# The exponential of the last clip's gating on GpSimd instead of ScalarE

### What does this kernel compute?

```python
logits = xf @ gate_w + gate_b
probs = jax.nn.softmax(logits, axis=-1)
top2_vals, top2_idx = jax.lax.top_k(probs, 2)
cw = zeros((N, E)).at[arange(N)[:, None], top2_idx].add(top2_vals)
for w1, bb1, w2, bb2, we in experts:      # we: that expert's column of cw
    h = gelu(xf @ w1 + bb1)               # the exact Gelu
    acc += we[:, None] * (h @ w2 + bb2)
```

### Which lines change?

ScalarE's entry for the last clip's exponential goes, and one is put at the end of GpSimd's list. There a tensor of the constant e, set by VectorE at the start, is raised to the power of the logits less their maximum. VectorE's operation 9 waits for the new semaphore. Clips 0 to 2 stay as they were.

```diff
--- before.py
+++ after.py
@@ -11,6 +11,7 @@
 
 
 
+import math
 from contextlib import ExitStack
 
 import concourse.bass as bass
@@ -127,7 +128,7 @@
             ('hid', 1, 3), ('hid', 1, 2), ('hid', 1, 7), ('exp', 1, 3), ('evar', 2), ('trans', 1), ('exp', 1, 2),
             ('exp', 1, 0), ('exp', 1, 1), ('hid', 2, 6), ('hid', 2, 4), ('hid', 2, 5), ('hid', 2, 1), ('hid', 2, 2),
             ('hid', 2, 0), ('hid', 2, 3), ('hid', 2, 7), ('exps', 2), ('trans', 2), ('out', 3), ('evar', 3),
-            ('result', 1), ('exps', 3), ('hid', 3, 5), ('hid', 3, 1), ('hid', 3, 4), ('hid', 3, 0), ('hid', 3, 2),
+            ('result', 1), ('hid', 3, 5), ('hid', 3, 1), ('hid', 3, 4), ('hid', 3, 0), ('hid', 3, 2),
             ('hid', 3, 3), ('trans', 3), ('result', 2), ('spr', 3, 0), ('spr', 3, 1), ('spr', 3, 2), ('hid', 3, 6),
             ('hid', 3, 7), ('spr', 3, 3), ('result', 3)],
     },
@@ -143,7 +144,7 @@
             ('gather', 0, 2)],
         28: [('eun', 2)],
         31: [('prod', 1, 2), ('prod', 1, 3), ('prod', 1, 0), ('prod', 1, 1), ('gather', 1, 0), ('gather', 1, 1),
-            ('gather', 1, 2)],
+            ('gather', 1, 2), ('exps', 3)],
     },
     'dve': {
         (6, 0): [('gate', 0)],
@@ -195,6 +196,7 @@
     ('read w', 1), ('write w', 2), ('read w', 2), ('store', 1), ('store', 2), ('store', 3)]
 GATING_OPS = 12
 GATING_EARLY = 9
+EXP_BY_POOL = (3,)
 GATING_NEEDS = {4: 3, 5: 3, 6: 5, 7: 5, 8: 5, 10: 9, 11: 8, 12: 11}
 BELOW_ALL = 3e38
 DU_BY_DVE = 2
@@ -356,7 +358,7 @@
         hidden = sb("hidden", [P, EXPERTS, T])
         for name, i in IN_HIDDEN.items():
             w[name] = hidden[0:SHAPES[name][0], i, 0:2 * DIN].rearrange("p (a b) -> p a b", a=2)
-        logits, probs, two_best = (sb(n, [CT, CHUNKS, EXPERTS]) for n in ("logits", "probs", "two_best"))
+        logits, probs, two_best, euler = (sb(n, [CT, CHUNKS, EXPERTS]) for n in ("logits", "probs", "two_best", "euler"))
         weight = sb("weight", [CT, CHUNKS, EXPERTS])
         weight_t = sb("weight_t", [P, T])
         spread_w = sb("spread_w", [P, EPAIRS, T])
@@ -417,6 +419,8 @@
         gathered = sem("gathered")
         gating = sem("gating")
         exps_ready = sem("exps_ready")
+        exps_by_pool = sem("exps_by_pool")
+        euler_set = sem("euler_set")
         stored = [sem("stored0"), sem("stored1")]
 
         def col(name, k=0):
@@ -1038,7 +1042,10 @@
                                     w["gate_b"][:], ALU.add).then_inc(taken(("logit", c)), 1)
                     return
                 if i == GATING_EARLY:
-                    v.wait_ge(exps_ready, c + 1)
+                    if c in EXP_BY_POOL:
+                        v.wait_ge(exps_by_pool, EXP_BY_POOL.index(c) + 1)
+                    else:
+                        v.wait_ge(exps_ready, c + 1)
                 if i in (1, 2, 3):
                     ins = v.max(ordered[:, i - 1], logits[:, i - 1])
                 elif i == 4:
@@ -1113,6 +1120,7 @@
             v.memset(un[:, :, PAD + T:], 0.0)
             v.memset(weight_t[:], 0.0)
             v.memset(two_best[:], BELOW_ALL)
+            v.memset(euler[:], math.e).then_inc(euler_set, 1)
             v.memset(eun[:], 0.0).then_inc(eun_zeroed, 1)
             v.memset(h_padded[:, :, 0:SHIFT], 0.0)
             v.memset(h_padded[:, :, SHIFT + T:], 0.0).then_inc(pads_zeroed, 1)
@@ -1164,6 +1172,10 @@
                     wait_taken(g, ("exp", n, pair))
                     g.wait_ge(w_in[n], 16 * PAIR)
                     g.tensor_tensor(prod[:, pair], prod[:, pair], spread_w[:, pair], ALU.mult).then_inc(prod_by_pool, 1)
+                elif kind == "exps":
+                    g.wait_ge(euler_set, 1)
+                    g.wait_ge(gating, GATING_OPS * n + 4)
+                    g.tensor_tensor(probs[:], euler[:], probs[:], ALU.pow).then_inc(exps_by_pool, 1)
                 elif kind == "skip":
                     wait_loaded(g, "ident", "cols")
                     g.tensor_scalar(skip[:, n], w["ident"][:], col("D", n), None, ALU.mult).then_inc(skip_ready, 1)
```

### What did one profiled run look like?

The page is one execution under the profiler, slowest core; times in us unless marked ns, Lnnn a source line. Parts: engine busy times, 40 slices in busy tenths (PEclk is TensorE's granted clock), DMA queues, the critical chain, the costliest instruction groups (busy, mean ns, idle before and its releaser), DMA issues.

```text
span 228.4 us, 2842 instructions; the slowest of 8 cores (221.5 to 228.4 us)
## 1 busy us (share of the span) xinstructions
PE 181.4 (79%) x772; PEld 88.4 (39%) x772; DVE 193.5 (85%) x264; ACT 151.6 (66%) x274; POOL 133.9 (59%) x67
## 2 busy tenths in 40 slices
PE   6499992976769799937393399949769999989994
PEld 3366331522325255305121144333224546336543
DVE  2785599999899999899999999999999969914651
ACT  3035799998397937890699639769872578623750
POOL 1000002698996977497847570999899958980000
PEclk9999999799999979995559559995995999999999
DMA  6820165933699900089949919708900006014000
GB/s 133 233 49 0 37 140 117 223 77 104 132 229 213 211 5 6 32 225 214 218 97 255 209 24 226 156 2 192 211 0 3 18 0 135 6 36 118 0 20 17
DMA packets 12509, 24.70 MB, mean 108 GB/s; under 512 B 2914, under 2 KB 9550, under 8 KB 12494
## 3 DMA queue, kind: packets, MB, share of 16 engines
q1 hardware_dynamic: 12350, 24.48, 47.8%
q10 hardware_dynamic: 144, 0.03, 0.1%
HBM read 22.36 MB, written 2.15 MB: 107 GB/s over the span
## 4 chain that ended last, share of the span: by engine, by line
PE 43%; ACT 22%; issue 17%; DVE 10%; DMA 4%; SPq 2%; DVEq 0%; ACTq 0%
PE ps_job L583 32%; ACT dec L911 12%; PE ps_du L583 6%; PE ps_b L583 5%; DVE ps_b L1081 4%; ACT L770 3%; DVE states L1097 3%; ACT dec L835 3%; DMA drep<-delta_scratch 2%; DMA hidden<-in_dtw 2%; SPq L495 1%; DVE states L1130 1%; ACT delta L776 1%; SPq L511 1%; ACT bc L776 1%
## 5 line engine op out<-in xcount | busy, mean ns | idle before, releaser
L1183 POOL TENSOR_TENSOR states<-states,bcrep 128x1500 f32<-128x1500 f32 (+1 forms) x33 | 106.0, 3226 | 19.5 <-DVE states L1097 11.9
L1097 DVE TENSOR_TENSOR_SCAN states<-dec,ps_b 128x750 f32<-128x750 f32 x64 | 106.5, 1696 | 1.2 <-ACT dec L911 1.2
L911 ACT ACTIVATE dec<-drep,decay 128x374 f32<-128x374 f32 x112 | 56.9, 594 | 14.6 <-DMA drep<-delta_scratch 12.6
L1081 DVE TENSOR_TENSOR ps_b<-ps_du,bcrep 128x750 f32<-128x750 f32 x64 | 57.2, 928 | 0.6 <-PE ps_du L583 0.4
L583 PE MATMUL ps_du<-du,w_sel_d 128*128 128x375 f32 x64 | 31.3, 578 | 23.5 <-DVE ps_b L1081 22.2
L583 PE MATMUL ps_job<-eun,w_w 128*128 128x375 f32 x54 | 22.4, 534 | 7.3 <-ACT hidden L776 5.8
L770 ACT ACT_TABLE_LOAD x21 | 26.9, 1283 | 1.1 <-PEq L1202 0.7
L583 PEld LDWEIGHTS ps_du<-du,w_sel_d 128*128 128x128 f32 x64 | 11.7, 208 | 37.8 <-issue 32.2
L583 PE MATMUL ps_job<-states,w_sum_n 128*32 128x375 f32 x256 | 25.3, 538 | 0.2 <-DVE states L1130 0.2
L1155 POOL TENSOR_TENSOR un<-cen,sq 128x377 f32<-128x377 f32 x3 | 3.0, 984 | 34.0 <-ACT sq L816 34.0
L776 ACT ACTIVATE hidden<-ps_job,w_cols 128x375 f32<-128x375 f32 x27 | 14.8, 573 | 6.8 <-PE ps_job L583 6.3
(11 more groups left out here) (135 smaller groups left out, 234.6 us busy)
## 6 DMA issues: line engine op xcount, KB each, us to landing
bcrep<-bc_scratch SPq DMA_DIRECT2D x60, 187.5 KB, 6.3
drep<-delta_scratch SPq DMA_DIRECT2D x28, 187.5 KB, 6.2
spread_w<-weight_scratch SPq DMA_DIRECT2D x6, 375.0 KB, 5.1
delta_scratch<-delta SPq DMA_DIRECT2D x7, 187.5 KB, 2.6
x_or_prod<-in_x SPq DMA_DIRECT2D x4, 187.5 KB, 4.0
w_w<-in_w SPq DMA_DIRECT2D x1, 512.0 KB, 6.0
bc_scratch<-bc SPq DMA_DIRECT2D x8, 46.9 KB, 4.3
out<-result SPq DMA_DIRECT2D x4, 93.8 KB
```

The costliest lines, as they stand in the source:

```text
L911: ins = act.activation(dec[:, step % DEC_SLOTS, k * T + 1:k * T + T], drep[:, n % 2, g, seg(r)], ACT.Exp, scale=decay[:, 1, at:at + 1])
L1081: v.tensor_tensor(ps_b[:, part].rearrange("p (a b) -> p a b", b=T), ps_du[:, step % 2, 0:T].unsqueeze(1).to_broadcast([P, NG // 2, T]), bc ...
L1097: v.tensor_tensor_scan(states[:, step % ST_SLOTS].rearrange(flat)[:, part][:, order], dec[:, step % DEC_SLOTS, r + i * half:r + i * half + ...
L1183: g.tensor_tensor(states[:, step % ST_SLOTS, part], states[:, step % ST_SLOTS, part], bcrep[:, n % 2, 1, part], ALU.mult).then_inc(weighte ...
```

### What were the times without the change?

| | before |
|---|---|
| median of 3 runs | 228.85 us |
| the profiled execution's own time | 230.3 us |
| its span, slowest core | 228.4 us |
| spans of all cores | 221.5 to 228.4 us |
| busy, PE / DVE / ACT / POOL | 181.4 / 193.5 / 151.6 / 133.9 us |
| chain that ended last: PE / ACT / issue / DVE | 43% / 22% / 17% / 10% |
| ScalarE table loads | 21, of 1283 ns |
| POOL busy tenths, last 6 of 40 slices | 9 8 0 0 0 0 |

### Faster or slower?

The kernel now needs 2.3% more time.

The changed kernel took 236.24 us (median of 4 runs, 232.35 to 239.16), the kernel before 228.64 us (4 runs). Their ratio is 1.0227 with a 95% interval of 1.0174 to 1.0279: 0.0227 x 228.64 = 5.2 us slower (4.0 to 6.4). Here and in the experiments the medians can lie further apart than the ratio says, since in some executions the cores of one die show a lower clock from early on, and the ratio leaves those executions out. The profiled execution took 232.35 us; its slowest core was core 5, with a span of 229.9 us.

What follows compares the result with a forecast made beforehand. TensorE was taken to set the pace at the program's end. The likeliest case, a power of 0.5 to 2 us with no delay and 0.2 us won, gave 228.7 us, 8 times in 10 between 227.7 and 231.2.

Steps and rivals of the forecast that it cites:

- TensorE sets the pace there: End of the program: TensorE is busy in every microsecond from 208 to 216 us, at full granted clock, its queue in order.
- ScalarE's freed time is worth 0.2 to 0.3 us: Last clip: ScalarE loses a 0.22 us instruction and its 2.46 us wait, so hidden layers follow TensorE closer; about 0.3 us.
- The power has 1.9 us before it delays anything: Last gating: GpSimd's power may start at 210.79 and end at about 212.7 without delaying TensorE's transposes at 213.71.
- A power of 0.5 to 2 us: GpSimd, last gating: likeliest case, with no delay and 0.2 us won; thirty times the multiply's price per element gives 1.7 us.
- Beyond 1.9 us each microsecond moves the end by one: Last clip: power time past the 1.9 us slack delays the end equally, since everything behind the transposes hangs on them.
- The slower way that the prediction named: GpSimd's power at a hundred times the multiply's price: 5.3 us, 3.4 past the slack, 232.2 us; over 1% slower: chance 0.23.

### Why was the prediction wrong?

The kernel was forecast practically unchanged at 228.7 us, with 227.7 to 231.2 as the range; its median was 236.24 us, and against the kernel before it became 5.2 us slower (4.0 to 6.4).

**The main cause** is the time that GpSimd takes for e to the power of 125 x 24 elements: 4.20 us, where ScalarE's Exp took 0.22. The last clip's weights come 2.5 us too late for TensorE, and after that wait its clock falls to half for a while on most cores, which adds 1.4 to 1.6 us on five of them and almost 3 us on one. With a multiply put in place of the power and all else as changed, the kernel took 0.9972 of the time before (0.9925 to 1.0018), and the stretch from the last gating's logits to the last result went from 20.4 us back to 16.6 (before: 16.8). With plain multiplies of 3.66 us in the power's place, that stretch was 19.9 us and the kernel took 1.0168 of the time before (1.0071 to 1.0265): it is the length of the work that costs.

**TensorE sets the pace there: right.** From 208 to 216 us it was busy without a gap before the change, and the delay of the weights reached it whole: with 0.54 us less work on GpSimd it waited 0.54 us less.

**ScalarE's freed time is worth 0.2 to 0.3 us: right.** With the multiply the end stretch was 16.80 - 16.56 = 0.24 us shorter. Most of it, 0.19 us, lies in one group of hidden-layer matmuls right behind the transposes, which on core 0 took 0.80 us instead of 0.99. In the kernel's own time the gain can't be told from nothing. The table loads stayed 21, as forecast.

**The power has 1.9 us before it delays anything: nearly right.** The work of 4.20 us made TensorE wait 2.52, which gives 4.20 - 2.52 = 1.68 us. With the power taken of a third of the elements, 1.87 us of GpSimd work in all, TensorE waited 0.18 us and the kernel took 0.9998 of the time before (0.9962 to 1.0033).

**"A power of 0.5 to 2 us": this step failed.** The power took 4.20 us. Its size was guessed, as up to thirty times the multiply's price per element; no row had a power. Two sizes, 4.20 us for 24 elements of a partition and 1.68 us for 8, give 0.158 us per element and 0.42 us beside that, 0.158/0.0021 = 75 times the multiply. The "GPSIMD Engine Reference" of the Trainium skill (Performance versus the Vector engine, 3.1) lists 4497 ns for a plain two-input add of 2048 elements; 2.2 ns each is the estimate from it. The multiplies of this kernel agree, at 2.1 ns, and such a price carried over to another operation of the same engine and the same instruction form was off by the factor of 75. The slower way that the prediction named, a power worked out at a hundred times the multiply's price per element, was the right mechanism, but had been counted as the less likely one. Its power of 5.3 us was 1.1 us too long, and yet its time of 232.2 us, 3.4 us over the kernel before, fell short of the measured 5.2 (4.0 to 6.4), because it left out the clock.

**"Beyond 1.9 us each microsecond moves the end by one": this held for the wait and missed what follows it.** By that rule the power costs 4.20 us less the 1.68 that it has free and the 0.2 that ScalarE gains: 2.3 us. In the profile the end stretch grew by 20.44 - 16.80 = 3.64 us on average, and on the slowest core to 21.99, 4.8 us over the 17.16 that this core had before. The wait explains 2.5 us of the average, less the 0.2 of the freed time, and the clock the rest: 13.00 - 11.71 = 1.3 us behind the transposes. After the same wait of 2.52 us, the same TensorE work from the weights' transposes to the end took 11.71 us on two cores at clock 1.00, 13.1 to 13.3 on five (one of them at 0.87 over the stretch) and 14.66 at 0.77 on one. Where the clock was at half, matmuls took nearly twice as long: two that read the hidden layers 1.52 us instead of 0.85, and on the slowest core two spreading matmuls 2.81 instead of 1.48. With the wait filled by three matmuls whose output nobody reads, it took 11.7 us on all eight cores, and the kernel 1.0106 of the time before (1.0049 to 1.0164), against 1.0212 (1.0113 to 1.0311) without them on the same chip. 1.0106 means 2.4 us, about the 2.3 of the rule. These two intervals overlap, so what the clock costs is shown by the 11.7 us on all cores and not by the kernel's time.

**What stays open:** which cores lose the clock after an equal wait, and what is left between the 3.6 us of the average core, the 4.8 of the slowest and the 5.2 (4.0 to 6.4) of the whole. A time set by the slowest of eight cores, each of which may lose 0, 1.5 or 3 us, lies above the average loss. One run fits this without proving it: with six filling matmuls, which overran the wait, the end stretch was 20.53 - 16.80 = 3.7 us longer and took 20.4 to 20.7 us on every core, and the kernel took 1.0168 of the time before (1.0086 to 1.0250), which is 3.8 us.

### What carries over to other kernels?

Before an operation is moved to another engine, have its own duration there; the price of a multiply on that engine says nothing about a power. Count the slack on the chain that waits for it, here 1.68 us, and ask what the busiest engine does when it runs out: here a wait of 2.5 us in a stretch that is otherwise full cost 1.4 to 1.6 us more on five cores and almost 3 us more on one, through the clock. If such a wait can't be avoided, matmuls to no purpose that end before it does may keep the clock; three of them were enough here.

### What did the runs show of the hardware?

- GpSimd's float32 power: 4.20 us for 24 elements of each of 125 partitions, 1.68 us for 8, the same to 0.01 us on every core.
- TensorE waits of 2.52 us (power) and 1.98 us (multiplies), behind stretches at clock 1.00, were followed by half clock on 6 and 4 of 8 cores (2.52 us, two profiles) and on 5 of 8 (1.98 us); waits of 0.18 to 0.30 us on none of 16. The loss came in steps: 0, 1.3 to 1.6, or 2.9 to 3.0 us on top of the 11.7 that the stretch takes.
- A float32 matmul is two records in the trace: six of 128x384 on a 128x128 matrix show as x12 and take 4.14 us at clock 1.00, 0.69 us each.
